# Two attention layers over eight images: maxima transposed an end step later, the scale chain moved behind them, and constant matmuls at the ends of the builds

## The diff under test

On PE, `end_step` transposes the maxima one end step of the same layer later: in paired slots and in layer 1 ahead of that step's own work, in layer 0's unpaired slots (`lone`) after it. ACT's copy follows. In `first_end` PE multiplies constants (`keep_busy`) into an accumulator bank that is free there: 2 and 4 matmuls ahead of the bank's row tiles, 3 ahead of the next row tile, 6 ahead of the transposes in layer 0, and 4 ahead of them in layer 1. On DVE, the five parts of the scale chain and the scaled bias stand behind the end steps 0 to 5 of the last pair slot, where two parts stood in its main steps and the others ahead of the end steps 0 to 3.

```diff
+    BUSY_BANK, BUSY_ROW, BUSY_TURN = (2, 4), 3, (6, 4)
...
@@ PE, end_step
                 rows_from = T[layer] - PER
+                lone = layer == 0 and two_rows
+                if not lone and s == rows_from + 1 and g + 1 < NG:
+                    turn()
...
-                if s == rows_from and g + 1 < NG:
+                if lone and s == rows_from + 1 and g + 1 < NG:
                     turn()
...
+            def keep_busy(layer, times):
+
+                every = w16[:, :, :].rearrange("p a w -> p (a w)")
+                for _ in range(times):
+                    pe.matmul(acc_ps[layer][:, :], ident16[:, :], every[:, 0:GROUP], start=True, stop=True,
+                              skip_group_check=True)
+
             def first_end(layer, b, k, two_rows, turn):
                 if layer == 0:
+                    if k == 0:
+                        pe.wait_ge(phi_ready, group_no(b + 1, 0) + 1)
+                        pe.sem_inc(y_seen, 1)
                     if k < 2:
+                        keep_busy(0, BUSY_BANK[k])
                         row_bank(b, 0, k, two_rows)
                         return
                     k -= 2
+                    if k == 0:
+                        keep_busy(0, BUSY_ROW)
                 row_tile(b, layer, 1, 0, k, two_rows)
                 if k == 0:
+                    if layer == 1:
+                        pe.wait_ge(v32_ready[1], group_no(b + 1, 0))
+                        pe.sem_inc(y_seen, 1)
+                    keep_busy(layer, BUSY_TURN[layer])
                     turn()
...
@@ ACT, end_step
-            def end_step(layer, b, g, k):
+            def end_step(layer, b, g, k, lone=False):
                 tile = NC - PER + k + 2
-                if g + 1 < NG and tile == T[layer] - 1:
+                if not lone and g + 1 < NG and tile == T[layer] - 1:
                     max_rows(b, layer, g + 1)
...
                     exp_bank(b, g, tile - NC)
+                    if lone and g + 1 < NG and tile == T[0] - 1:
+                        max_rows(b, 0, g + 1)
...
@@ DVE, pair_slot
                             if (kt, c) == (6, 1):
                                 peak_of_image(e + 1)
-                            if (kt, c) == (6, 2):
-                                image_scales(e + 1, 0)
-                            if (kt, c) == (6, 3):
-                                image_scales(e + 1, 1)
                 for n, (layer, k) in enumerate(PAIR_END):
-                    if s == NG - 2 and more and n < 3:
-                        image_scales(e + 1, 2 + n)
-                    if s == NG - 2 and more and n == 3:
-                        scale_bias(e + 1)
                     if layer == 1:
                         end_step(1, b, s, k, False, "pair")
                     else:
                         end_step(0, e, s + 1, k, False, "pair")
+                    if s == NG - 2 and more and n < 5:
+                        image_scales(e + 1, n)
+                    if s == NG - 2 and more and n == 5:
+                        scale_bias(e + 1)
```

More of the change, by code:

```diff
@@ L937, in solo_slot @@
                 for _, k in SOLO_END[layer]:
-                    end_step(layer, b, g, k)
+                    end_step(layer, b, g, k, layer == 0)
                 take_sums(b, layer, g)
```

## What the kernel has to compute

```python
def layer0(x):                                  # x: 8 x 64 x 64 x 64, n = 4096 positions
    g_x, theta_x, phi_x = conv1x1(x, g), conv1x1(x, theta), conv1x1(x, phi)   # 32 channels each
    f = einsum('bcn,bcm->bnm', theta_x, phi_x)
    y = einsum('bnm,bcm->bcn', softmax(f), g_x)
    f1 = einsum('bcn,ck->bnk', phi_x, mb)       # mb: 32 x 256
    y1 = einsum('bnk,ck->bcn', softmax(f1 * 32 ** -0.5), mb)
    return conv1x1(y, W) + x + conv1x1(y1, Wz1)

def layer1(x):                                  # xf: 64 x 4096 for each image
    adj = softmax(einsum('bic,bcj->bij', xf.T, xf))
    return (adj @ (xf.T @ weight)).T + x

out = layer1(layer0(x))
```

## Where the time went without the edit

| | before |
|---|---|
| median of 3 runs (us) | 5410.97 (5408.94 to 5412.94) |
| profiled execution: time, span (us) | 5419.38, 5417.6 |
| PE busy (us, share of the span) | 4930.1, 91% |
| DVE busy | 4577.8, 84% |
| ACT busy | 3487.1, 64% |
| POOL busy | 3468.7, 64% |
| chain of waits, by engine | PE 66%, DVE 25%, ACT 4%, POOL 3%, issue 2% |
| mean granted TensorE clock | 0.954 |

### Its profile

One profiled execution on the slowest core, in us unless ns is written; L12 is line 12 of the kernel. 1 busy time (PEld: TensorE's weight loads), 2 busy tenths in 40 slices (PEclk: granted clock), 3 DMA queues, 4 the chain that ended last, 5 costly groups with the idle time before them and its releaser, 6 DMA issues.

```text
span 5417.6 us, 131438 instructions
## 1 busy us (share of the span) xinstructions
PE 4930.1 (91%) x54408; PEld 2988.5 (55%) x54408; DVE 4577.8 (84%) x7688; ACT 3487.1 (64%) x5313; POOL 3468.7 (64%) x3054
## 2 busy tenths in 40 slices
PE   5777999889998899988999899997999989999999
PEld 2443666546665466655656456664566645666566
DVE  7978999789987899878988789987889878997676
ACT  4666666666667666666666666666666666666655
POOL 4766666666667666666666666666666666666434
PEclk8988999889999899989999899998999989999999
DMA  0000000000000000000000000000000000000000
GB/s 21 11 7 1 8 8 8 5 2 8 8 8 5 4 9 5 8 5 4 9 8 5 5 4 9 8 7 3 4 9 8 8 3 3 4 3 4 4 4 5
DMA packets 17187, 34.25 MB, mean 6 GB/s; under 512 B 3600, under 2 KB 4304, under 8 KB 16592
## 3 DMA queue, kind: packets, MB, share of 16 engines
q1 hardware_dynamic: 16592, 25.85, 1.7%
HBM read 17.45 MB, written 8.39 MB: 5 GB/s over the span
## 4 chain that ended last, share of the span: by engine, by line
PE 66%; DVE 25%; ACT 4%; POOL 3%; issue 2%; SPq 0%; DMA 0%; DVEq 0%; ACTq 0%; POOLq 0%
PE acc_ps L409 17%; DVE max_part L1267 10%; PE row_ps L358 7%; PE row_ps L359 7%; PE col_ps L383 7%; PE col_ps L382 7%; PE row_ps L355 7%; PE col_ps L379 6%; DVE w_rest L1299 5%; PE acc_ps L414 2%; PE acc_ps L413 2%; POOL w_rest L1013 2%; DVE max_cols L1289 2%; DVE neg_max L1272 1%; PE turn_ps L512 1%
## 5 line engine op out<-in xcount | busy, mean ns | idle before, releaser
L1013 POOL TENSOR_TENSOR w_rest<-w_exp 128x512 f16<-128x512 f32 x2672 | 3062.4, 1161 | 1717.4 <-ACT w_exp L802 1684.9
L802 ACT ACTIVATE w_exp<-col_ps,scales 128x512 f32<-128x512 f32 x4096 | 2808.3, 687 | 1687.7 <-PE col_ps L383 1068.5
L1267 DVE TENSOR_REDUCE max_part<-row_ps 128x1 f32<-128x512 f32 x4096 | 2717.3, 683 | 668.7 <-PE row_ps L359 443.9
L409 PE MATMUL acc_ps<-v,w_exp 128*128 128x65 f16 (+1 forms) x14336 | 1726.7, 207 | 88.5 <-DVE w_rest L1299 77.6
L409 PE MATMUL acc_ps<-v,w_rest 128*128 128x65 f16 (+1 forms) x14336 | 1714.2, 207 | 0.0
L409 PEld LDWEIGHTS acc_ps<-v,w_exp 128*128 128x128 bf16 x14336 | 1250.1, 99 | 674.6 <-DVE w_rest L1299 169.5
L409 PEld LDWEIGHTS acc_ps<-v,w_rest 128*128 128x128 f16 x14336 | 1200.7, 99 | 449.0 <-issue 28.5
L1299 DVE TENSOR_TENSOR w_rest<-w_exp 128x512 f16<-128x512 f32 x1424 | 1207.6, 851 | 54.9 <-ACT w_exp L802 54.5
L355 PE MATMUL row_ps<-k,q 96*128 96x512 f16 x2048 | 816.6, 402 | 136.7 <-DVE max_part L1267 110.0
L358 PE MATMUL row_ps<-k1a,q1a 128*128 128x512 f16 x2048 | 803.6, 392 | 20.1 <-POOL q1a L1031 15.2
L359 PE MATMUL row_ps<-k1b,q1b 66*128 66x512 f16 x2048 | 807.9, 394 | 0.0
(11 more groups left out here) (157 smaller groups left out, 4725.5 us busy)
## 6 DMA issues: line engine op xcount, KB each, us to landing
x_sb<-x_dram SPq DMA_DIRECT2D x128, 128.0 KB, 2.8
out_dram<-out_sb SPq DMA_DIRECT2D x64, 128.0 KB, 2.4
w_stat<-wstat_dram SPq DMA_DIRECT2D x1, 192.0 KB, 2.6
w_proj<-weights_dram SPq DMA_DIRECT2D x1, 144.0 KB, 3.0
bank<-bank_dram SPq DMA_DIRECT2D x1, 128.0 KB, 2.1
g_bias<-g_bias_dram SPq DMA_DIRECT2D x1, 64.0 KB, 2.0
ident<-ident_dram SPq DMA_DIRECT2D x1, 64.0 KB, 2.3
w_out<-out_w_dram SPq DMA_DIRECT2D x1, 32.0 KB, 2.2
```

The costliest lines, as they stand in the source:

```text
L409: mm = pe.matmul(at, part, values, start=opens, stop=last, skip_group_check=True)
L802: act.activation(w_exp[layer][:, t % PER, :], col_bank_of(layer, t, two_cols(b, layer, g)), ACT.Exp, scale=by).then_inc(exp_ready[layer], 1)
L1013: pool.tensor_tensor(w_rest[layer][:, c, :], w_exp[layer][:, c, :], upper(exp_upper[layer], c, 0, GROUP), ALU.subtract)\
L1267: v.tensor_reduce(max_part[layer][:, i, kt:kt + 1], row_bank_of(layer, i, two), AX_X, ALU.max)\
```

## Forecast, written ahead of the run

PE was taken to bound the kernel in paired slots, DVE close behind. Terms of 25, 48 and 45 us summed to 118 us, discounted to 90, giving 5320 us, range 5265 to 5375 us.

## Measured

Change in run time: -2.2%.

The changed kernel takes 5293.62 us (5284.21 to 5296.54, four runs) against 5411.95 us in the same comparison: a ratio of 0.9778, with a 95% interval of 0.9761 to 0.9795, so 111 to 129 us less. The profiled execution took 5294.37 us, span 5292.6 us, 125 us less than that of before.

A forecast was written before the change was run, and what follows sets the result against it.

The forecast's parts named there:

- That waits cost twice: PE's waits for maxima, 87.3 us in all: longer ones cost their own length and the granted clock falling behind them.
- The later transpose, 25 us forecast: 42 pair slots with a layer-0 transpose, waits about 0.9 us each: a third of 38 us returns at row tiles.
- The scale chain, 48 us forecast: Six last pair slots: wait and clock worth about 10 us each, about 2 us back through delayed splits.
- The constants, 45 us forecast: At the builds' ends constants fill idle PE time and mostly hold the clock at 1.0: 3 us for each of 15.
- The discount, from a sum of 118 us to 90 us: Whole sum cut from 118 to 90 us, as some clock falls will only move to the next wait.
- The way to slower: DVE limits, scale chain delays end-step splits, clock falls anyway, constants obstruct PE at 1.2 GHz: about 5440 us; slower 0.03.

## Review

### Why the prediction was right in its range, and where its terms missed

The forecast was 5320 us, with 5265 to 5375 us; 5293.62 us was measured, inside the range, and 26 us below the forecast value. The main cause of the gain is that PE no longer stands and waits for the row maxima: its waits for them fell from 87.3 to 15.0 us, and with them went most falls of the granted clock behind such waits, time at 1.2 GHz going from 498 to 265 us. The three parts of the change are worth 67, 26 and 33 us by the medians of kernels that have one of them alone, together 126 us against the 118 us of the whole; the later transpose is half of it. The forecast's three terms were 25, 48 and 45 us. Their sum of 118 us equals what was measured by luck: one term was far too low and two too high, and the errors cancel.

- **That waits cost twice, in themselves and in the clock behind them,** held. The last pair slot of an image was 70.8 us long and became 6.9 us shorter. Of these, 2.75 us are the wait itself, and 4.15 us are the clock: constants put into that wait, with the wait left as long as it was, brought 4.15 us. They hold 2.4 us for the fall behind this slot's own wait, and 1.75 us for the end of a fall that began behind a wait of 0.7 us at the end of the slot before. The Trainium skill, "TensorE: Matmul & The Clock Gate", section "HAM oscillation — how this bites in real kernels", tells of the same chain: a wait lets the clock be throttled, and the work behind it starts cold. The waits of its example are DMA waits of some 3 to 5 us. The trace agrees on the chain, with a clock of 0.53 over the 16 us behind the wait of 2.85 us, and goes further: here falls also came behind waits of 0.7 us.
- **The later transpose, 25 us forecast,** was mis-sized by more than half: it gave 51 us in the first six pair slots of every image pair, in the full change as well as alone, and alone it made the kernel 67 us faster. Three things were wrong. The wait in each of the 42 slots was put at 0.9 us, 38 us in all, by taking off some 20 us for builds and unpaired slots; it was 0.7 us in each, 29.4 us in all. DVE was said to give a third of the wait back at the row tiles; it gave back nothing, each ordinary slot being 0.77 us shorter where its wait had been 0.7 us, although DVE is busy for 67.5 of 73.2 us. And these slots were taken as free of clock falls, as the one read, at a clock of 1.00, was. Five of the seven sixth slots had one, behind a layer-0 wait of only 0.7 us, worth 2.5 to 2.7 us each in the slot (three constants in that wait left none) and 1.75 us more in the next one, and three ordinary slots had one, worth 1.6 to 3.2 us.
- **The scale chain, 48 us forecast,** was over-sized: moved alone it gave 26 us. Six last pair slots were to gain 8 us each, some 10 us for wait and clock less 2 us given back. In the full change four of them gained 6.9 us, the others 3.6 and 6.2 us, 37.4 us in sum, and 7 us of that are the ends of the sixth slots' falls, which belong to the later transpose. The wait was sized rightly, 2.75 us. The clock was not: PE's 17 us of work at a clock of 0.53 were said to need 10 us at full speed, so 7 us for the fall, and the fall cost 2.4 us inside its slot, 3.4 and 0.9 us in two slots where it lasted for longer and for shorter. At full clock PE was busy for only 10.9 of the 14 us behind the same wait, and got through 145 matmuls where it got through 113 at 0.52: 28% more, not twice as many, so the other engines' waits took back much of what the clock gave.
- **The constants, 45 us forecast,** gave 33 us alone and 31 us at the edges in the full change, 2 us for each of 16 build ends instead of 3 for each of 15. They do sit inside the waits, as said. But falls are left in every edge: behind layer 0's build the clock over 25 us rose from 0.59 to 0.86 in one edge and to only 0.80 in the five others between image pairs.
- **The discount, from a sum of 118 us to 90 us,** failed as well. It rested on falls that would only move to the next wait. Little of that was seen: in the pair slots of the kernel after one short fall is left (a clock of 0.66 over 5 us), in a slot that had none before and became 0.9 us longer, and the last edge has more time at 1.2 GHz than before (24 against 14 us) and became 2.5 us longer. The opposite was seen too. With three constants in the sixth slots' wait, the last slots, 60 us later and with the same wait of 2.85 us, had a fall behind it in two of six cases, where before they had one in all six. But with constants at the ends of the builds alone, which are in neither slot, it was four of six. Why a fall follows one such wait and not the next is open: no run here tells a cause from chance, and the kernel before itself ranged from 5391 to 5424 us over twenty runs.
- **The way to slower,** with DVE as the true limit, would have shown as waits for row banks in place of waits for maxima. The largest group of those waits went from 110.0 to 112.1 us.

### What to carry to other kernels

On a kernel whose TensorE is busy for over nine tenths of the time, look for the short waits at the joints of stages, and read the granted clock of the 15 us behind each: the price of a wait is its own length plus what the slow stretch behind it costs, also where that stretch runs into the next stage. That second price is less than what PE's busy time at the lower clock suggests, as long as other engines also set the pace (2.4 us here where 7 us were expected). An in-order engine that has to ask for a result should ask one work item later, and side work of the producer belongs behind the result, not ahead of it. Where nothing useful fits, matmuls of constants into a free accumulator bank, somewhat fewer than the wait is long, held the clock in most of the places tried here. And measure each part alone before trusting a sum: here three terms were off by 42, 22 and 12 us, and the sum still met the measured gain.

### What the runs showed of the hardware

A wait of 0.7 us in a stream that is otherwise dense could be enough to let the clock fall. In the kernel before a fall followed it in five of seven sixth slots and in three of the 35 ordinary ones, and with three constants in the seven waits none followed. A wait of 2.85 us was not always enough: in the kernel with constants only in the sixth slots, four of six such waits were followed by 14 us at 1.00, and in the kernel with constants only at the ends of the builds two of six. The same waits at the same places in the kernel before were followed by clocks of 0.52, 0.90, 0.52, 0.63, 0.63 and 0.53. So falls are counted over all places of a kind, and one place proves little. One fall of some 10 us behind the sixth slots' wait cost 2.5 to 2.7 us in that slot and 1.75 us in the next, some 4.3 us together; one behind the last slots' wait cost 2.4 us up to the end of its slot.

Instructions of DVE on one to six elements took either 0.14 to 0.22 us or 0.9 to 1.0 us. The long ones in the scale chain stood beside GpSimd's subtractions; in the kernel before, first DVE, then POOL, in order of time:

```profile
1019.27 0.92 DVE L1183 TENSOR_SCALAR bound<-bound 128x6 f32<-128x6 f32 x1
1020.23 0.17 DVE L1139 TENSOR_SCALAR pow_dn<-bound 128x6 uint32<-128x6 uint32 x1
...
1022.02 0.22 DVE L1206 SCALAR_TENSOR_TENSOR scales<-scales,w_i 128x3 f32<-128x3 f32 x1
...
1023.38 1.01 DVE L1228 TENSOR_SCALAR scales<-scales 128x2 f32<-128x2 f32 x1
```

```profile
1019.13 1.04 POOL L1013 TENSOR_TENSOR w_rest<-w_exp 128x512 f16<-128x512 f32 x1 [0.77 <-ACT w_exp L802]
1023.16 1.20 POOL L1013 TENSOR_TENSOR w_rest<-w_exp 128x512 f16<-128x512 f32 x1 [2.99 <-ACT w_exp L802]
```

Both long ones start inside a GpSimd instruction and end within 0.03 us of its end (1020.19 against 1020.17, 1024.39 against 1024.36); the short one at 1022.02 falls where GpSimd idles. The Trainium skill, "SBUF — State Buffer", section "Who interferes with whom", says that the two engines share a pair of ports as an exclusive lock, and that `tensor_scalar` can be among those that need it. The trace agrees in these two cases; no run here took GpSimd's work away to test it.
